# Three VectorE operations in place of five for the factors of the second modulation part, in a fused AdaLN, Mamba-2 and mixture-of-experts block

### What does this kernel compute?

```python
# x is (4, 1024, 128) in float32
mod = (_silu(L0_c) @ L0_wmod).reshape(4, 6, 1, -1)
sa, ca, ga, sb, cb, gb = (mod[:, i] for i in range(6))
ga = (2 * (ga >= 0) - 1) * jnp.maximum(jnp.abs(ga), 0.25)     # the factors: sign times max(|.|, 0.25)
gb = (2 * (gb >= 0) - 1) * jnp.maximum(jnp.abs(gb), 0.25)
h = _layernorm(x) * (1 + ca) + sa
x = x + ga * attn(h)      # layernorm, in_proj, conv, silu, SSM scan, gate, norm, out_proj, then an MLP with gelu
h = _layernorm(x) * (1 + cb) + sb
x = x + gb * ffn(h)       # top-2 of 8 experts, each of hidden size 256, gated
return x
```

### What was edited?

`gains` copied the two factors' raw values from PSUM to SBUF (which released the bank) and then took four operations in SBUF: twice the truth of `>= 0`; the absolute value; minus one; and the maximum with 0.25 times the sign. After the change the first operation reads PSUM and gives half the sign (+0.5 or -0.5), the second reads PSUM again and gives 4 times the value times half the sign, that is twice the absolute value, and releases the bank; the third takes the maximum with 0.5 and multiplies by half the sign. The values are the same. The small copies into `sbT` and `cb1T` and all lists and banks stay.

```diff
@@ gains_(u), VectorE
                 dve.wait_ge(S["modb_ps"], 1)
                 dve.tensor_copy(sbT[:, :], where["modb"][:, 2 * D:2 * D + 1])
                 ts(cb1T[:, :], where["modb"][:, 2 * D + 1:2 * D + 2], 1.0, None, ALU.add)
-                dve.tensor_copy(gains[:, :], where["modb"][:, 0:2 * D]).then_inc(S["modb_read"], 1)
+                mod = where["modb"][:, 0:2 * D]
+                ts(gsign[:, :], mod, 0.0, 0.5, ALU.is_ge, ALU.subtract).then_inc(S["gain_chain"], 1)
+                dve.wait_ge(S["gain_chain"], 1)
+                stt(gains[:, :], mod, 4.0, gsign[:, :], ALU.mult, ALU.mult).then_inc(S["modb_read"], 1)
                 dve.wait_ge(S["modb_read"], 1)
-                ts(gsign[:, :], gains[:, :], 0.0, 2.0, ALU.is_ge, ALU.mult).then_inc(S["gain_chain"], 1)
-                dve.wait_ge(S["gain_chain"], 1)
-                stt(gains[:, :], gains[:, :], -1.0, gains[:, :], ALU.mult, ALU.max).then_inc(S["gain_chain"], 1)
-                ts(gsign[:, :], gsign[:, :], -1.0, None, ALU.add).then_inc(S["gain_chain"], 1)
-                dve.wait_ge(S["gain_chain"], 3)
-                stt(gains[:, :], gains[:, :], 0.25, gsign[:, :], ALU.max, ALU.mult).then_inc(S["ga_ready"], 1)
+                stt(gains[:, :], gains[:, :], 0.5, gsign[:, :], ALU.max, ALU.mult).then_inc(S["ga_ready"], 1)
```

### What did one profiled run look like?

How to read it: one execution, slowest core, us unless ns; L and a number is a source line. 1 busy time by engine, 2 the same in 40 slices (tenths; PEclk the granted TensorE clock), 3 DMA queues, 4 the chain that set the end, 5 groups by cost and what they waited for, 6 DMA issues and landing times.

```text
span 103.1 us, 1994 instructions; the slowest of 8 cores (102.1 to 103.1 us)
## 1 busy us (share of the span) xinstructions
PE 91.8 (89%) x570; PEld 78.3 (76%) x570; DVE 82.9 (80%) x276; ACT 58.5 (57%) x137; POOL 62.2 (60%) x102
## 2 busy tenths in 40 slices
PE   3467698999999999999969999899999989999990
PEld 1340694878886869966648998798899979999990
DVE  5799999956999997994581679589669989998961
ACT  5101643937666890066669725685937968846600
POOL 5047798640053599999769970832956628588600
DMA  2889897100000000000000000000000000000101
GB/s 60 135 275 269 277 287 285 34 0 0 0 0 0 10 3 0 0 3 0 0 0 6 0 0 0 0 6 0 0 0 0 6 3 0 0 0 0 54 3 51
DMA packets 3742, 4.56 MB, mean 44 GB/s; under 512 B 402, under 2 KB 3091, under 8 KB 3476
## 3 DMA queue, kind: packets, MB, share of 16 engines
q1 hardware_dynamic: 3588, 4.30, 15.1%
q10 hardware_dynamic: 144, 0.13, 0.4%
HBM read 4.17 MB, written 0.26 MB: 43 GB/s over the span
## 4 chain that ended last, share of the span: by engine, by line
PE 63%; DVE 18%; POOL 7%; issue 6%; ACT 4%; DVEq 0%; POOLq 0%
PE bank L234 57%; POOL rstd L1159 3%; DVE stats L811 2%; DVE bank L973 1%; POOL Ddiag L1189 1%; PE bank L331 1%; DVE cv L852 1%; DVE yt L979 1%; DVE cent L827 1%; DVE h L841 1%; PE bank L271 1%; POOL var_e L1156 1%; DVE H L786 1%; DVE mv L816 1%; PE bank L446 1%
## 5 line engine op out<-in xcount | busy, mean ns | idle before, releaser
L1284 POOL TENSOR_TENSOR late<-late,tbc 128x512 f32<-128x512 f32 x12 | 15.5, 1288 | 8.3 <-DVE tbc L1090 7.9
L234 PE MATMUL bank<-w_hi,wexp_hi 128*128 128x256 f32 x64 | 19.0, 297 | 0.0
L234 PE MATMUL bank<-w_lo,wexp_hi 128*128 128x256 f32 x64 | 18.0, 281 | 0.1
L234 PE MATMUL bank<-w_hi,wexp_lo 128*128 128x256 f32 x64 | 17.9, 279 | 0.0
L762 ACT ACTIVATE bank<-bank,b1e_half 128x256 f32<-128x256 f32 x30 | 11.9, 442 | 2.5 <-PE bank L234 2.3
L1075 DVE SCALAR_TENSOR_TENSOR late<-bank,vec,combB 128x256 f32<-128x256 f32 x30 | 12.8, 476 | 0.2 <-issue 0.2
L234 PEld LDWEIGHTS bank<-w_lo,wexp_hi 128*128 128x128 f32 x64 | 12.0, 188 | 0.3 <-DVE w_lo L1016 0.3
L234 PEld LDWEIGHTS bank<-w_hi,wexp_hi 128*128 128x128 f32 x64 | 12.1, 188 | 0.2
L234 PEld LDWEIGHTS bank<-w_hi,wexp_lo 128*128 128x128 f32 x64 | 12.1, 188 | 0.0
L1159 POOL TENSOR_TENSOR rstd<-var_e,minus_half 128x2 f32<-128x2 f32 x14 | 10.0, 714 | 1.2
L852 DVE SCALAR_TENSOR_TENSOR cv<-bank,convh,cv 128x256 f32<-128x256 f32 x24 | 10.4, 474 | 0.1
(11 more groups left out here) (210 smaller groups left out, 244.1 us busy)
## 6 DMA issues: line engine op xcount, KB each, us to landing
late<-in_moe_w1T SPq DMA_DIRECT2D x2, 1024.0 KB, 10.4
xin<-in_xin SPq DMA_DIRECT2D x4, 128.0 KB, 4.2
wp<-in_in_projT SPq DMA_DIRECT2D x1, 322.0 KB, 5.2
wmod<-in_wmod SPq DMA_DIRECT2D x1, 256.0 KB, 7.2
w1m<-in_mlp_w1T SPq DMA_DIRECT2D x1, 256.0 KB, 10.1
w2m<-in_mlp_w2T SPq DMA_DIRECT2D x1, 256.0 KB, 9.9
wmod<-in_wmod ACTq DMA_DIRECT2D x1, 128.0 KB, 2.5
wout<-in_out_projT SPq DMA_DIRECT2D x1, 128.0 KB, 9.7
```

The costliest lines, as they stand in the source:

```text
L234: mm = lambda o, l, r, start, stop: pe.matmul(o, l, r, start=start, stop=stop, skip_group_check=True)
L1284: tt(acc[:, m_, :, :], acc[:, m_, :, :], gg[:, n % RG, :, :], ALU.add).then_inc(S["acc_added"], 1)
```

### How long did it take before?

| what | value |
|---|---|
| median of 3 runs | 105.17 us (104.93 to 105.53) |
| the profiled execution's own time | 104.8 us |
| its span on the slowest core (first to last instruction) | 103.1 us |
| spans of the 8 cores | 102.1 to 103.1 us |
| granted TensorE clock | 1.0 on all cores |
| busy: TensorE, VectorE, GpSimd, ScalarE | 89%, 80%, 60%, 57% |

### Faster or slower?

The edit saved 0.79% of the run time.

The kernel after takes 104.40 us (median of 5 runs, 104.11 to 104.64) against 105.17 us before (5 runs, 104.93 to 105.53). The ratio is 0.9921, with a 95% interval of 0.9893 to 0.9950: 0.8% faster, where no change was forecast. The profiled execution took 104.64 us, with spans of 101.7 to 102.9 us on the eight cores.

What follows compares the result with a forecast made beforehand. The prediction took the chain through GpSimd's shift, ScalarE's cent and TensorE's transposes to set the end, with VectorE's factors beside it. Of 0.5 us VectorE time removed, 0 to 0.1 us reaches the end: 105.1 us, between 104.7 and 105.5 us.

Steps and rivals of the forecast that it cites:

- the 0.5 us saved on VectorE: VectorE's block on the factors: ending at about 17.7 instead of 18.21 us, some 0.5 us shorter, beside the chain.
- its next step: VectorE's den after the block: comes forward by at most 0.03 us, since it reads ew, finished by ScalarE at 18.14 us.
- The durations: VectorE's two new reads of PSUM: estimated at 0.41 and 0.45 us; the last operation, 0.42 us, stays.
- GpSimd's first use of the factors: GpSimd at 18.63 us, 0.4 us after the factors were ready: doesn't move, as GpSimd was at its own list.
- The later release of the PSUM bank: Bank 3, released at about 17.2 instead of 16.74 us: costs nothing, as its transposes come nine steps down TensorE's list.
- The side effect on the chain: GpSimd's shift, 0.26 us long, would run beside a VectorE operation out of PSUM instead of in SBUF: allowed 0.05 us.
- the sum: Whole kernel: 0.5 us of VectorE time removed, of which 0 to 0.1 us reaches the end.
- the chance of 0.82 for no change: Whole kernel: 0.82 for within 0.5%, against 0.11 for faster and 0.07 for slower by over 0.5%.

### Why was the prediction wrong?

The main cause of the measured 0.8% (105.17 to 104.40 us): the change took away VectorE's sign operation from SBUF to SBUF, beside which a small GpSimd operation on the chain, the shift of unit 0's layernorm, had taken 0.25 instead of 0.19 us. TensorE waits through ScalarE's cent for that shift, so its pause ahead of unit 0's transposes became 0.06 us shorter, and TensorE's clock then rose from its lower to its higher level earlier: 2.88 us after the pause, averaged over the cores, instead of 4.16 us, and at the latest after 4.08 us instead of 5.59 us. The sign operation read from PSUM, with all five operations kept, gave the same gain alone (104.25 us against 105.07 us, ratio 0.9916); one SBUF operation beside the shift, whose result nothing reads, took it away from the three-operation version (105.23 us, ratio 1.0008); and a product in TensorE's pause gave most of it to the otherwise unchanged old kernel (104.45 us, ratio 0.9940).

Point by point:

- The prediction said that the 0.5 us saved on VectorE lies off the path. That was right. VectorE's block of operations on the factors became 0.55 us shorter, and its next step still started 0.03 us after ScalarE's exponential, behind 0.45 us of idle time. The version that kept all five operations and read the sign from PSUM had a block of 1.99 us and was as fast as the changed kernel with its 1.33 us (104.25 and 104.40 us).
- The durations were right: the reads from PSUM took 0.41 and 0.42 us where 0.41 and 0.45 us had been estimated. GpSimd's first use of the factors was said not to move. It still began only when GpSimd had finished its own list, but counted from the transposes that came 0.17 us later (0.62 instead of 0.45 us behind them), which cost nothing that shows. The later release of the PSUM bank cost nothing either, as forecast; the transposes that take it stand eight steps down TensorE's list, not nine as was said ahead of the result.
- The side effect on the chain was named, and its first link sized well: the shorter shift was allowed 0.05 us and gave 0.06 us (0.19 to 0.20 us instead of 0.25). The same operation took 0.19 us elsewhere in the trace before, which is what gave it away.
- The step that failed is the sum, "0 to 0.1 us reaches the end". It took the 0.05 us allowed for the shift as if all that follows simply moved up by it, and put the rest at nothing. But TensorE was still at its low clock there: eight 256-column products took 3.62 us just behind the pause, 0.43 us from start to start, against 0.22 us at the high level. Here the shorter pause went with an earlier rise, and each us that the rise comes earlier is worth about 0.4 us (2.15 us earlier gave 0.78 us). The longest time from the transposes to the end of a core fell from 84.93 to 84.28 us, 0.65 us, and 0.06 us came from the shift directly; the measured 0.77 us is a little more than this sum, which rests on one profiled execution of each kernel.
- The range of 104.7 to 105.5 us and the chance of 0.82 for no change had no room for this: no term for the clock stood in it, though the rows that show the low level were in the same stretch of the trace.

Two notes on how the Trainium skill bears on this. Its page "SBUF — State Buffer", section "Who interferes with whom", says that a VectorE `tensor_scalar` in a two-port mode and a GpSimd instruction contend for a shared pair of ports, and that the one issued second is blocked; "VectorE: DVE Perf Modes", section "Why PSUM operands drop a tier", says that a PSUM operand rules that mode out. The trace agrees: the sign took 0.29 us from SBUF and 0.41 us from PSUM, and the shift beside it 0.25 and 0.19 to 0.20 us. Beside the SBUF sign the shift ended 0.06 us behind the sign (17.12 and 17.06 us). In the kernel after, the last of the three operations meets a GpSimd variance step in the same way: that step took 0.39 us instead of 0.22 us and ended 0.05 us behind it (18.40 and 18.35 us), off the path.

The page "TensorE: Matmul & The Clock Gate", section "What's actually happening", says that the clock is low by default, that activity releases it, and that the observation runs free of the kernel, so that the transition point varies. The trace agrees that it varies, but by more than the 500 ns either way that the page gives: rises differed by 2.2 to 3.0 us between cores that run the same program in one execution. Here the spread as a whole moved with the pause.

What stays open is why 0.06 us of pause is enough. The runs show that the rises come earlier when the shift loses its neighbour, with five operations on VectorE as well as with three, and when a product is put into the pause. That the 0.06 us of pause is the link between neighbour and clock is argued from these: no run changed the pause by so little with VectorE's operations left alone, and the added product gives TensorE more work as well as less idle time. The rule by which the chip decides is not shown.

### What carries over to other kernels?

Before an early change is called off the path, look at whether TensorE has reached its high clock by then: if equal products start 0.43 us apart in one stretch and 0.22 us apart later, the pauses ahead of the step may be worth more than their length: here 0.06 us less on GpSimd in front of one went with 0.77 us at the end. Look too for small GpSimd operations on the chain that take longer than their twins (0.25 us and 0.19 us here): an SBUF operation of VectorE beside them may be moved, or read from PSUM, even if it gets slower itself. With one program on eight cores the core that ends last sets the time, by a late rise or a late start, so compare all cores and not the profiled slowest one.

### What did the runs show of the hardware that had not been expected?

- With a pause of TensorE that was 0.06 us shorter, the mean rise of its clock came 1.3 us earlier and the latest one 1.5 us.
- TensorE had been busy at the low clock for nearly all of the 6 us ahead of the pause without a rise on any core: this is the row of the slowest core before (the stretch and its length, then the busy us and the instructions of TensorE, its weight loads, VectorE, ScalarE and GpSimd, then granted clock, DMA share, GB/s). Products of 259 columns start 0.43 us apart in it.

```profile
11.00:17.00 6.00, 5.87 (x24) 5.28 (x24) 5.76 (x29) 2.14 (x6) 5.34 (x12) 1.00 0.95 298
```

- In the old kernel with one product added in TensorE's pause, right ahead of the transposes of unit 0, these began 0.05 us after the end of the cent that they wait for, on all eight cores; in every other version they began 0.14 us after it. With 0.14 us of idle time ahead, TensorE picked up the wait 0.09 us sooner than with 0.21 us or more.
